# Expert rows added to the residual by indirect scatters with addition, in place of gathers at the end

## What was changed

The stage before now also stores the residual to the output. The gates are computed ahead of the token list, and the listing matmuls list the gate of each slot beside its token. All eight rows of b2 are loaded in 128 copies (3.1 MB) into SBUF. For each tile VectorE adds b2 as it takes the product out of PSUM, ScalarE multiplies by the slot's gate, and GpSimd adds the rows to the output in HBM with one indirect scatter; padding slots get a row number past the output and are skipped. Each scatter waits for the one before it to land. The end of the stage (b2's product, the gathers, the additions and the stores) is gone, and experts 3 to 6 are loaded after the first gather has landed. The core of the diff:

```diff
+                        if total_out is not None:
+                            sp.wait_ge(totalled, t + 1)
+                            for p0, p1 in ((0, 112), (112, TT)):
+                                sp.dma_start(total_out[t * TT + p0:t * TT + p1, :], total[p0:p1, t]).then_inc(total_stored, 16)
...
-                for e in (0, 1, 2):
+                for e in (0, 1):
                     load_expert(e)
                 sp.dma_start(b1_sb[:, :, :], b1.rearrange("e (m f) -> f e m", f=P), allow_slow_non_contiguous=True).then_inc(b1_loaded, 16)
-                load_expert(7)
+                sp.dma_start(b2_wide[:, :, :].rearrange("p e d -> p (e d)"),
+                             b2.rearrange("(o e) d -> o (e d)", o=1).partition_broadcast(P)).then_inc(b2_loaded, 16)
+                for e in (2, 7):
+                    load_expert(e)
                 sp.wait_ge(list_kept, 1)
                 sp.wait_ge(which_s, 1)
+                sp.wait_ge(fetched[0], 16)
                 for e in (3, 4, 5, 6):
                     load_expert(e)
-                for i in range(TILES):
-                    sp.wait_ge(down_kept, i + 1)
-                    sp.dma_start(down_dram[i * T:(i + 1) * T, :], slots[:, 2 + i % 2]).then_inc(down_stored[i % 2], 16)
-                sp.wait_ge(down, TILES)
-                sp.dma_start(b2_sb, b2).then_inc(b2_loaded, 16)
-                for t in range(NT):
-                    sp.wait_ge(summed, t + 1)
-                    for p0, p1 in SPRAY:
-                        sp.dma_start(out[t * TT + p0:t * TT + p1, :], x_rows[p0:p1, t]).then_inc(out_stored, 16)
-                sp.wait_ge(out_stored, 32 * NT)
...
+                def gather(i):
                     if i >= 2:
                         pool.wait_ge(x_turned, i - 1)
                     pool.indirect_dma_start(out=slots[:, i % 2], out_offset=None, in_=y_dram[:, :],
                                             in_offset=bass.IndirectOffsetOnAxis(ap=tokens_i[:, i:i + 1], axis=0)).then_inc(fetched[i % 2], 16)
-                pool.wait_ge(down, TILES)
-                for i in range(2):
-                    pool.wait_ge(down_stored[i], 16 * ((TILES - i + 1) // 2))
-                for t in range(NT):
-                    for m in range(2):
-                        pool.indirect_dma_start(out=picks[:, m, t], out_offset=None, in_=down_dram[:, :],
-                                                in_offset=bass.IndirectOffsetOnAxis(ap=slot_pair_i[:, m, t:t + 1], axis=0)).then_inc(picked[m][t], 16)
+
+                def scatter(i):
+                    pool.wait_ge(down_kept, i + 1)
+                    if i >= 1:
+                        pool.wait_ge(scattered, 16 * i)
+                    else:
+                        pool.wait_ge(rows_of_s, 1)
+                    pool.indirect_dma_start(out=out[:, :], out_offset=bass.IndirectOffsetOnAxis(ap=rows_i[:, i:i + 1], axis=0),
+                                            in_=slots[:, 2 + i % 2], in_offset=None, bounds_check=N - 1, oob_is_err=False,
+                                            compute_op=ALU.add).then_inc(scattered, 16)
+
+                pool.wait_ge(list_kept, 1)
+                for i in range(TILES):
+                    gather(i)
+                    if i >= 4:
+                        scatter(i - 4)
+                for i in range(TILES - 4, TILES):
+                    scatter(i)
+                pool.wait_ge(scattered, 16 * TILES)
...
+                    op = pe.matmul(ps[4][0:T, 0:2 * TILES], onehot[:, i], listing[:, i], start=(i == 0), stop=(i == PAIRS - 1))
...
-                pe.wait_ge(down_kept, TILES)
-                for t in range(NT):
-                    op = pe.transpose(ps[2 + t // 4][0:NE, (t % 4) * TT:(t % 4 + 1) * TT], gates[:, t], g.ident[0:TT, 0:TT])
-                op.then_inc(gates_turned, 1)
-                pe.wait_ge(gates_kept, 1)
-                pe.wait_ge(b2_loaded, 16)
-                for t in range(NT):
-                    if t >= 2:
-                        pe.wait_ge(bias_added, t - 1)
-                    for h in range(2):
-                        op = pe.matmul(ps[(0, 1, 5, 6)[2 * (t % 2) + h]][0:TT, 0:HID], gate_rows[:, t * TT:(t + 1) * TT],
-                                       b2_sb[:, h * HID:(h + 1) * HID], start=True, stop=True)
-                    op.then_inc(biased, 1)
...
+                def weigh_down(i):
+                    act.wait_ge(b2_added, i + 1)
+                    act.activation(slots[:, 2 + i % 2], slots[:, 2 + i % 2], ACT.Copy, scale=slot_gate[:, i:i + 1]).then_inc(down_kept, 1)
...
+                step(dve.tensor_tensor(gates[:, :, :], diff[:, :, :], top[:, :, 2:3].broadcast_to([TT, NT, NE]), ALU.mult))
+                step(dve.tensor_tensor(of_gates[:, :, :, :], choice[:, :, :, :], gates[:, :, :].unsqueeze(1).broadcast_to([TT, 2, NT, NE]), ALU.mult))
+                step(dve.tensor_reduce(gate_pair[:, :, :], of_gates[:, :, :, :], AX_X, ALU.add))
...
+                step(dve.tensor_tensor(listing[:, :, 0], pair_tile.unsqueeze(2).broadcast_to([TT, PAIRS, TILES]), wide(tile_id, PAIRS), ALU.is_equal))
+                step(dve.tensor_tensor(listing[:, :, 1], listing[:, :, 0],
+                                       gate_pair[:, :, :].rearrange("p n t -> p (n t)").unsqueeze(2).broadcast_to([TT, PAIRS, TILES]), ALU.mult))
...
-                step(dve.tensor_copy(slot_pair_i[:, :, :], slot_pair[:, :, :]))
-                step(dve.tensor_tensor(gates[:, :, :], diff[:, :, :], top[:, :, 2:3].broadcast_to([TT, NT, NE]), ALU.mult))
-                step(dve.tensor_tensor(of_gates[:, :, :, :], choice[:, :, :, :], gates[:, :, :].unsqueeze(1).broadcast_to([TT, 2, NT, NE]), ALU.mult))
-                step(dve.tensor_reduce(gate_pair[:, :, :], of_gates[:, :, :, :], AX_X, ALU.add))
+                dve.tensor_copy(slot_gate[:, :], ps[4][0:T, TILES:2 * TILES])
+                step(dve.tensor_copy(row_of[:, :], ps[4][0:T, 0:TILES]))
+                step(dve.tensor_scalar(pad_row[:, :], ps[4][0:T, TILES:2 * TILES], 0.0, 4.0 * N, ALU.is_equal, ALU.mult))
+                step(dve.tensor_tensor(row_of[:, :], row_of[:, :], pad_row[:, :], ALU.add))
+                dve.tensor_copy(rows_i[:, :], row_of[:, :]).then_inc(rows_of_s, 1)
...
+                def add_b2(i, e):
+                    dve.wait_ge(down, i + 1)
+                    if i == 0:
+                        dve.wait_ge(b2_loaded, 16)
+                    if i >= 2:
+                        dve.wait_ge(scattered, 16 * (i - 1))
+                    for h in range(2):
+                        part = slice(h * HID, (h + 1) * HID)
+                        op = dve.tensor_tensor(slots[:, 2 + i % 2, part], ps[5 + h][0:T, 0:HID],
+                                               b2_wide[:, bass.ds(e, 1), part].squeeze(1), ALU.add)
+                    op.then_inc(b2_added, 1)
...
+                    e = dve.value_load(which_i[0:1, 1, i:i + 1], min_val=0, max_val=NE - 1)
                     dve.wait_ge(up, i + 1)
                     if i >= 2:
                         dve.wait_ge(hid_turned, i - 1)
                     dve.tensor_copy(up_rows[:, i % 2], ps[2][0:T, 0:HID]).then_inc(up_kept, 1)
                     if i + 1 < TILES:
                         keep_x(i + 1)
-
-                for t in range(NT):
-                    dve.wait_ge(biased, t + 1)
-                    for h in range(2):
-                        op = dve.tensor_tensor(x_rows[:, t, h * HID:(h + 1) * HID], x_rows[:, t, h * HID:(h + 1) * HID],
-                                               ps[(0, 1, 5, 6)[2 * (t % 2) + h]][0:TT, 0:HID], ALU.add)
-                    op.then_inc(bias_added, 1)
-                for t in range(NT):
-                    dve.wait_ge(bias_added, t + 1)
-                    for m in range(2):
-                        dve.wait_ge(picked[m][t], 16)
-                        if m == 1:
-                            dve.wait_ge(first_added, t + 1)
-                        dve.scalar_tensor_tensor(out=x_rows[:, t], in0=picks[:, m, t], scalar=gate_pair[:, m, t:t + 1], in1=x_rows[:, t],
-                                                 op0=ALU.mult, op1=ALU.add).then_inc(first_added if m == 0 else summed, 1)
+                    if i >= 1:
+                        add_b2(i - 1, before)
+                    before = e
+                add_b2(TILES - 1, before)
```

More of the change, by code:

```diff
@@ L270, in stage_rows @@
 def stage_rows(nc, g, name, rows, linear=None, turn=None, sigmoid=False, times=None, total=None, z_rows=None,
-               gamma=None, beta=None, gamma_rows=None, beta_rows=None, dst_T=None, y_dram=None, gate=None, refill=None):
+               gamma=None, beta=None, gamma_rows=None, beta_rows=None, dst_T=None, y_dram=None, gate=None, refill=None, total_out=None):
     g.new_stage()
@@ L310, in stage_rows @@
         totalled = g.sem(f"{name}_totalled")
+        total_stored = g.sem(f"{name}_total_stored")
         stats_s = [g.sem(f"{name}_stats_s{i}") for i in range(2)]
@@ L364, in _ @@
```

(61 more changed lines are left out.)

## The program it belongs to

```python
logits = xn @ gate_w
top_logits, top_idx = jax.lax.top_k(logits, TOP_K)            # TOP_K = 2
top_gates = jax.nn.softmax(top_logits, axis=-1)
gates = jnp.zeros((T, EXPERTS), xn.dtype).at[jnp.arange(T)[:, None], top_idx].set(top_gates)
h = jax.nn.gelu(jnp.einsum('td,edh->teh', xn, w1) + b1, approximate=False)
y = jnp.einsum('teh,ehd->ted', h, w2) + b2
...
return x + jnp.einsum('ted,te->td', y, gates)
```

## Baseline

| | us |
|---|---|
| time, median of 3 runs (3331.1 to 3332.76) | 3331.26 |
| the profiled execution's own time | 3330.81 |
| span of the profile | 3329.1 |
| TensorE busy in the span | 2835.7 (85%) |
| VectorE busy / ScalarE busy / GpSimd busy | 1859.9 / 774.9 / 83.2 |
| last matmul of the 27 tiles ends | 3274.64 |
| TensorE, gates by b2, 40 matmuls, from 3278.44 | 25.93 |
| VectorE, addition of two half rows of b2's product (125x384 each) | 1.02 |
| VectorE, gated additions to the residual, 20 of 125x768, from 3305.34 | 20.61 |
| VectorE, the three operations on the gates (now behind the token list) | 0.24, 0.33, 0.32 |

### Profiler output for the unedited kernel

One profiled execution on the slowest core, in us unless ns is written; L12 is line 12 of the kernel. 1 busy time (PEld: TensorE's weight loads), 2 busy tenths in 40 slices (PEclk: granted clock), 3 DMA queues, 4 the chain that ended last, 5 costly groups with the idle time before them and its releaser, 6 DMA issues. The chain is left out here.

```text
span 3329.1 us, 34768 instructions
## 1 busy us (share of the span) xinstructions
PE 2835.7 (85%) x10998; PEld 1859.5 (56%) x10999; DVE 1859.9 (56%) x3016; ACT 774.9 (23%) x1376; POOL 83.2 (3%) x102
## 2 busy tenths in 40 slices
PE   6887499977888858899999976999999998786996
PEld 4565376654344344555677743666666666454663
DVE  7887289962999962600356554544545546453114
ACT  1112111100556531100011124233232232111110
POOL 0000000000000000000000001000000000001113
PEclk9998699988999968999999987999999999897996
DMA  1000201111111101000100010000000000117225
GB/s 50 0 0 0 106 30 58 49 70 72 50 50 53 46 8 33 33 0 0 37 27 20 11 33 16 16 0 15 15 0 15 15 0 0 52 48 271 89 95 158
DMA packets 93703, 136.81 MB, mean 41 GB/s; under 512 B 18106, under 2 KB 70288, under 8 KB 93385
## 3 DMA queue, kind: packets, MB, share of 16 engines
q1 hardware_dynamic: 86995, 117.61, 10.4%
q0 software_dynamic: 6640, 18.32, 1.8%
HBM read 111.00 MB, written 24.83 MB: 41 GB/s over the span
## 5 line engine op out<-in xcount | busy, mean ns | idle before, releaser
L886 PE MATMUL bank<-gat_ring,ft_one 125*128 125x418 f32 x720 | 279.0, 528 | 69.8 <-DVE gat_ring L836 69.8
L1749 PE MATMUL bank<-att_prob,att_v 125*128 125x418 f32 x720 | 285.9, 513 | 2.7 <-ACT att_raw L1807 2.7
L1862 DVE TENSOR_REDUCE att_top<-bank 125x1 f32<-125x418 f32 x360 | 203.4, 589 | 144.2 <-PE bank L1721 139.6
L1814 ACT ACTIVATE att_prob<-bank 125x418 f32<-125x418 f32 x360 | 162.7, 521 | 419.6 <-PE bank L1739 419.3
L886 PEld LDWEIGHTS bank<-gat_ring,ft_one 125*128 125x128 f32 x720 | 130.1, 191 | 216.8 <-issue 109.1
L253 PE MATMUL bank<-y_mem,hot_dst 125*125 x1125 | 213.7, 343 | 36.0 <-DVE y_mem L201 33.4
L253 PEld LDWEIGHTS bank<-y_mem,hot_dst 125*125 x1125 | 152.6, 136 | 95.9 <-issue 56.5
L1029 DVE CUSTOM_DVE_ANT_0 counts_T<-a_wide,no_edge 125x1250 bf16<-125x1250 f32 x120 | 174.9, 1458 | 54.2 <-DMA a_wide<-a_rows_dram 35.1
L201 DVE TENSOR_SCALAR y_mem<-node_ids,edge_cols 125x1250 f16 x375 | 202.9, 541 | 0.0
L1873 DVE RECIPROCAL att_inv<-att_raw 64x1250 f32<-64x1250 f32 x12 | 95.5, 7960 | 174.6 <-ACT att_raw L1807 174.6
L799 ACT ACTIVATE gat_ring<-gat_ring,a_cols 125x1250 f32<-125x1250 f32 x120 | 159.3, 1335 | 131.5 <-DVE gat_ring L831 130.6
(11 more groups left out here) (392 smaller groups left out, 4169.2 us busy)
## 6 DMA issues: line engine op xcount, KB each, us to landing
moe_w<-in_L_ffn_w_dram SPq DMA_DIRECT2D x16, 1152.0 KB, 14.1
moe_down_dram<-moe_slots SPq DMA_DIRECT2D x27, 384.0 KB, 2.3
a_wide<-a_rows_dram SPq DMA_DIRECT2D x12, 610.4 KB
u_wide<-uv_rows_dram SPq DMA_DIRECT2D x12, 610.4 KB
v_wide<-uv_rows_dram SPq DMA_DIRECT2D x12, 610.4 KB
counts_T<-in_L_mix_w_qkv_dram SPq DMA_DIRECT2D x18, 384.0 KB
mix_w<-in_L_mix_W_qkv_dram SPq DMA_DIRECT2D x18, 384.0 KB, 3.9
att_w<-in_L_ffn_qkv_w_dram SPq DMA_DIRECT2D x18, 384.0 KB, 4.3
```

The lines of the kernel that those rows point to most:

```text
L886: op = pe.matmul(ps[3 * h + n][:, 0:w], ft_one[:, h, j], ring[:, i % SLOTS, c0:c0 + w], start=(j == 0), stop=(j == NT - 1))
L1749: op = pe.matmul(ps[n][:, 0:wd], v[:, j, h:h + 2], prob[:, i % 2, c0:c0 + wd], start=(j == 0), stop=(j == NT - 1))
L1862: dve.tensor_reduce(top[:, s % MC // NC, s % NC:s % NC + 1], ps[6 + s % 2][0:TT, 0:wd], AX_X, ALU.max).then_inc(reduced, 1)
```

## Forecast, written ahead of the run

The prediction took TensorE to pace the expert loop at 8.72 us a tile, followed by a 54.5 us tail. 3331.3 less 44 for the tail plus 1 at the stage's start gave 3288 us, range 3279 to 3299.

## Measured

New time over old: 0.9865, so faster.

| us | before | after |
|---|---|---|
| time, median (lowest to highest, 4 runs each) | 3332.01 (3331.1 to 3333.93) | 3288.28 (3285.61 to 3289.51) |
| span of the profiled execution | 3329.1 | 3283.7 |
| first GpSimd work of the last stage starts | 2994.42 | 2993.51 |
| last matmul ends | 3274.62 | 3273.19 |
| from there to the end of the span | 54.5 | 10.5 |

The ratio of the times is 0.9865, with a 95% interval of 0.9849 to 0.988: 1.2 to 1.5% faster.

A forecast was written before the change was run, and what follows sets the result against it.

The forecast's parts named there:

- the 44 us that were forecast: Behind the last matmul: replacing the 54.5 us tail by one short chain of 9 to 11 us saves about 44 us.
- The loop keeps its pace: Loop over 27 tiles: a scatter takes 5 to 7 us, below the 8.72 us of a tile on TensorE.
- the slow way the prediction had named: Loop: adding makes packets eight times as costly, chained scatters take 12 us each, end near 3385 us; chance of slower 0.09.
- The working behind the 5 to 7 us: Scatter in the loop: a gather's 3.9 us landing, with adding packets taking two to three times as long as 0.15 us.
- the 1.2 us that the prediction had for it: Packets of one 128-row gather: eight per engine at 0.15 us each, 1.2 us of its 3.9 us landing.
- The new tail: Behind the last matmul: b2's addition, gate and last scatter end the kernel 9 to 11 us later.
- addition and gate 1.9: Behind the last tile: addition of b2 about 1.0 us, gate on ScalarE 0.9 us.
- landing 5 to 7: Behind the last tile: the last scatter takes 5 to 7 us.
- up to 1 us of waiting: Last scatter: may wait 1 us, as the last two tiles end only 6 us apart.
- The front of the stage: Start of the last stage: gates 0.9 and 0.73, listing matmuls 0 to 1.5, first gather up to 3 back; together 0 to 1 us added.
- The stores of the residual one stage earlier: Stage before the experts: storing the residual to the output there is hidden.

## Afterwards

### Why the prediction was right

The main cause, shown: work that stood alone behind the loop over the experts' tiles now runs beside it. A token's two expert rows lie in different tiles, so the gathers started only when all tiles were done; a scatter needs its own tile alone. The stretch behind the last matmul fell from 54.5 us to 10.5, the 44 us that were forecast, and the loop kept 8.73 us a tile. That it is the place and not the kind of transfer is shown by holding all 27 scatters to the end: 3439.65 us, 106 more than the kernel with gathers beside it.

**The loop keeps its pace.** The prediction said that a scatter with addition would land in 5 to 7 us, under the 8.72 us of a tile. It landed in 5.4 us. With the addition left out a scatter landed in 3.1 us, and the time did not change (3287.12 us against 3288.28). The reserve is real but small: where scatters followed each other without a pause they came 6.3 us apart, 2.4 us less than a tile. With two scatters a tile, each landing before the next was issued, tiles came 13 us apart and the kernel took 3386.52 us. That is the slow way the prediction had named, a chain of scatters longer than a tile, and near its price (3385 us), though the sum differs: the prediction charged 27 tiles with 12 us each, and here 22 took 13.1, as five hold only padding.

The working behind the 5 to 7 us was wrong in its parts, and the errors nearly cancel. It guessed that an adding packet takes two to three times as long as a plain one, from a mean of 0.15 us a packet over packets of all sizes. In the traces a packet of a plain scatter carries two rows and takes about 0.25 us, an adding packet carries one row and takes 0.34: 1.4 times as long, but there are twice as many. For each of the 16 DMA engines four packets make 1.0 us a tile, and eight with the addition 2.7 (estimates from these packet times). A gather has four packets of 0.31 us, so the 1.2 us that the prediction had for it is right, though from eight packets of 0.15. And it started from the 3.9 us of a gather, where a plain scatter lands in 3.1.

**The new tail.** The prediction said 9 to 11 us; it is 10.5, but made up otherwise. The terms that it named, addition and gate 1.9, landing 5 to 7 and up to 1 us of waiting, add up to 7 to 10 us, so 1 to 2 us of its 9 to 11 had no term. Measured, addition and gate took 2.1 us from the last matmul (3273.19 to 3275.31). The last scatter was issued 0.8 us later and landed in 2.7 us, not 5 to 7, because its tile held only padding. It did not have to wait for the scatter before it, issued at 3270.50 and landed 2.7 us later. The other 4.9 us, to the end of the span, have no work in them that the profile shows. The kernels with plain scatters and with the scatters held end in the same way, 4.9 us behind their last landing (with two scatters a tile it was 4.3), so they belong to the end of the program when such a transfer is last. What they are stays open. The landing that was put too high and the end that had no term cancel; that the sum came out is luck.

The Trainium skill, in "DMA: Bandwidth & Descriptors", section "Anatomy of one DMA — SWDGE (gpsimd) path", gives a fixed cost of about 2.0 us for each DMA that GpSimd issues. The traces agree roughly: a scatter of only skipped rows landed in 2.7 us with the addition and 2.1 us without. The same page of the Trainium skill, under "Rules for kernel authors", says that an accumulating DMA must be waited for before other accesses to the same bytes, as updates are lost otherwise. Here each scatter waits for the one before it, and no run dropped the wait.

**The front of the stage.** The prediction mis-sized this: it said 0 to 1 us more, and from the first GpSimd work to the last matmul the stage took 279.7 us against 280.2, 0.5 less. The gates and the gated list did cost what was said, 1.75 us on VectorE's path up to the listing matmuls. The doubled columns of those matmuls cost nothing (8.79 us against 8.75), and the first gather won 1.9 us (5.50 against 7.39). With the loads of experts 3 to 6 no longer held behind it, the gather landed in 6.58 us and the time did not change measurably. So at least part of the 1.9 us does not come from that wait, and the changed order of the earlier loads is a likely cause that was not tested alone. How they share the gain stays open, as the first gather took between 5.4 and 6.3 us in four kernels that all had the wait. Another 0.3 us came at the last tile: TensorE waited 1.16 us for the last gelu and not 1.49, and in the kernel before ScalarE was still emptying a product ahead of it. The profiled executions differ by 45.4 us of span, 0.9 more than tail and front explain: that part lies ahead of the stage. Its first GpSimd work started between 2993.5 and 2996.6 us in the traces of all the kernels, in no order of old and new ones, so it is scatter of the runs and no part of the change.

**The stores of the residual one stage earlier** were said to be hidden, and are: over the last five blocks of rows of that stage, to the store of the logits, it was 45.85 us before (2943.55 to 2989.40) and 45.79 after (2942.52 to 2988.31), and from the store of the logits to their load in the next stage 2.39 us before and 2.45 after.

**What the tail had been made of.** The prediction removed it as a whole and needed no split. The split is worth knowing, as the parts that were taken away alone gave little. Without b2's product (26 us of TensorE), the old kernel took 3329.8 us, 3.6 less. Without nine tenths of the output's stores too, it took 3324.16 us. Three strands ran side by side: 26 us of TensorE, 30 us of gathers issued one by one by GpSimd, and 40 us of transfers. With b2 gone the stores ran among the gathers, and the gather that ended the chain took 12.8 us to land; without most stores it took 7.3. The gathers alone were not taken away.

### What to carry to other kernels

Where results are combined by gathers at the end, ask what each piece of the result waits for: a scatter with addition needs only its own piece and can run beside the next one, even if it is dearer. Price it as a chain (landing plus about 0.8 us to the next issue) and compare that with the period of the loop. Once it is longer, every tile pays the difference: here, with 22 full tiles, 2 us too many a tile would use up the 44 us (an estimate from these two figures), and 4.4 us too many made the kernel 53 us slower than the one with gathers. In a tail where several engines are busy side by side, taking one strand away shows little: here 26 us of TensorE were worth 3.6.

### What was not expected of the hardware

- An indirect scatter whose rows are all skipped still takes 2.7 us to land (2.1 without the addition), and GpSimd spends 1.55 us on its issue, about as long as on a full one. A plain scatter's issue took 0.98 us, so the addition costs GpSimd 0.57 us as well, which is as much as the two empty scatters differ by.
- With the addition, a transfer packet carried one row of 3,072 bytes and took 0.34 us; without it, a packet of a scatter carried two rows and took about 0.25 us. By the row the addition made the transfer some 2.6 times as dear (0.34 us against 0.13).
- Twice the columns (27 to 54) in forty small fp32 matmuls with 128-wide weights took no more time: 8.79 us against 8.75.
- In the kernel with two scatters a tile, TensorE stood idle 4.1 us for a gather, and the granted clock of the stretch from 3163 to 3176 us fell to 0.74 of full speed. Of its two levels, 2.4 and 1.2 GHz, it ran part of that stretch at the lower: twelve matmuls right behind the wait took 6.26 us in place of 4.04.
- A gather beside scatters with addition lands in 5.0 us, where 3.9 were seen beside plain stores and plain scatters.
